# Two query steps at a time on the matmul engine, sums of probabilities in four column groups, and small copies moved to the scalar engine

## The diff under test

The matmul engine takes two steps at once: maxima, scores, scores, maxima, values, values. The two partial sums are no longer added on VectorE; both go to the product with ones, in four column groups of 32 columns and 256 queries (in the last pass of a layer, two groups as before). One reciprocal of 256 columns replaces two, and two DMA issues of ScalarE spread it over the partitions. Spreading the maxima and the cast of the transposed row move to ScalarE. GpSimd issues the second load of bias rows ahead of its first addition.

```diff
-                pe.wait_ge(added, 4 * (PASSES[0] * l + n + 1))
-                after(pe, recips_ready, 2 * (PASSES[0] * l + n))
-                for e in range(2):
-                    done = pe.matmul(ps[own[e], 7, :], ones[:, :], acc[:, e * HALF:(e + 1) * HALF], start=True, stop=True,
-                                     tile_position=(0, HD * e))
+                pe.wait_ge(added, 3 * (PASSES[0] * l + n + 1))
+                pe.wait_ge(added_even, 3 * (PASSES[0] * l + n + 1))
...
+                for part, first in ((acc, True), (acc_even, False)):
+                    if n == PASSES[l] - 1:
...
+                    else:
+                        for i in range(4):
+                            done = pe.matmul(ps[i * HW:(i + 1) * HW, 7, 0:QUARTER], ones[:, 0:HW],
+                                             part[:, i * QUARTER:(i + 1) * QUARTER], start=first, stop=not first,
+                                             tile_position=(0, i * HW))
...
+            def two_steps(l, n, u):
+                max_ahead(l, n, u)
+                scores_ahead(l, n, u)
+                scores_ahead(l, n, u + 1)
+                max_ahead(l, n, u + 1)
                 values(l, n, u)
-                if u == STEPS - 1:
+                values(l, n, u + 1)
+                if u + 2 == STEPS:
                     sums(l, n)
...
+            def spread_max(l, n):
+                act.wait_ge(max_taken, steps_before(l, n + 1))
+                after(act, row_turned, PASSES[0] * l + n)
+                copy(nmax_all[:, :].rearrange("p (v t) -> p v t", t=KEY_TILES),
+                     nmax[:, n % 2:n % 2 + 1, :].to_broadcast([P, SET, KEY_TILES])).then_inc(max_spread, 1)
+            def row_out(l, n):
...
+                copy(rowf[:, :], turned[:, :]).then_inc(row_ready, 1)
+            def spread_recips(l, n):
+                act.wait_ge(recips_ready, recips_before(l, n) + 1)
+                after(act, an_ready, PASSES[0] * l + n)
+                for half in range(2):
+                    rows = recip_quarters[half * HW:half * HW + HD + 1:HD, :].rearrange("e (o s) -> e o s", o=1)
+                    act.dma_start(recip[:, half * QUARTER:(half + 1) * QUARTER],
+                                  rows.to_broadcast([2, HD, QUARTER])).then_inc(recip_loaded, 16)
...
-                if u == STEPS - 1:
-                    dve.wait_ge(added, 4 * passes + 3)
-                    dve.wait_ge(added_even, 3 * (passes + 1))
-                    dve.tensor_tensor(acc, acc, acc_even, ALU.add).then_inc(added, 1)
...
-                dve.reciprocal(recip[:, cols], ps[:, 7, cols]).then_inc(recips_ready, 1)
+                dve.reciprocal(recip_quarters, ps[:, 7, 0:QUARTER]).then_inc(recips_ready, 1)
...
-                    add_even(l, n, 2)
                     pool.wait_ge(sc_done, steps_before(l, n) + 4)
                     load_bias_rows(pool, l, n, 3, bias_loaded[n % 2][1])
+                    add_even(l, n, 2)
                     add_even(l, n, 4)
```

More of the change, by code:

```diff
@@ L84, with recips_before @@
 ROWS_BY_ACT = range(2, P // HW)
-RECIPS_AT, NORMALISE_AT = (2, 4), 6
+RECIPS_AT, SPREAD_AT, NORMALISE_AT = 0, 1, 6
 def steps_before(l, n):
     return STEPS * (PASSES[0] * l + n)
+def recips_before(l, n):
+    return (PASSES[0] - 1) * l + n
 def use_of(l, n):
@@ L170, in two_layers @@
         recip = spare[:, 0, 0:HALF]
+        recip_quarters = spare[:, 0, HALF:HALF + QUARTER]
         taken = spare[:, 1, 0:HALF]
@@ L294, in two_layers @@
         recips_ready = sem("recips_ready")
+        recip_loaded = sem("recip_loaded")
+        last_recip = sem("last_recip")
         an_ready = sem("an_ready")
@@ L657, in sums, with scores_ahead @@
             def sums(l, n):
-                pe.wait_ge(added, 4 * (PASSES[0] * l + n + 1))
-                after(pe, recips_ready, 2 * (PASSES[0] * l + n))
-                for e in range(2):
-                    done = pe.matmul(ps[own[e], 7, :], ones[:, :], acc[:, e * HALF:(e + 1) * HALF], start=True, stop=True,
-                                     tile_position=(0, HD * e))
+                pe.wait_ge(added, 3 * (PASSES[0] * l + n + 1))
+                pe.wait_ge(added_even, 3 * (PASSES[0] * l + n + 1))
+                if n > 0:
+                    pe.wait_ge(recips_ready, recips_before(l, n))
+                else:
+                    after(pe, last_recip, 2 * l)
+                for part, first in ((acc, True), (acc_even, False)):
+                    if n == PASSES[l] - 1:
+                        for e in range(2):
+                            done = pe.matmul(ps[own[e], 7, :], ones[:, :], part[:, e * HALF:(e + 1) * HALF], start=first,
+                                             stop=not first, tile_position=(0, HD * e))
+                    else:
+                        for i in range(4):
+                            done = pe.matmul(ps[i * HW:(i + 1) * HW, 7, 0:QUARTER], ones[:, 0:HW],
+                                             part[:, i * QUARTER:(i + 1) * QUARTER], start=first, stop=not first,
+                                             tile_position=(0, i * HW))
                 done.then_inc(sums_done, 1)
-            def attention_step(l, n, u):
+            def scores_ahead(l, n, u):
                 ahead, v = n + (u + AHEAD) // STEPS, (u + AHEAD) % STEPS
@@ L672, in attention_step, with max_ahead @@
                     scores(l, ahead, v)
+            def max_ahead(l, n, u):
                 of = n + (1 if u < LATE else 2)
@@ L797, in _ @@
                 for n in range(PASSES[l]):
-                    for u in range(STEPS):
-                        attention_step(l, n, u)
+                    for u in range(0, STEPS, 2):
+                        two_steps(l, n, u)
                 pe.wait_ge(probs_ready, steps_before(l, PASSES[l]))
@@ L851, in exps @@
                     if u % 2:
-                        act.wait_ge(added, 4 * before + max(1, u // 2))
+                        act.wait_ge(added, 3 * before + max(1, u // 2))
                     else:
@@ L861, in take_out @@
                 copy(taken, ps[:, 6, :]).then_inc(out_taken, 1)
+            def spread_max(l, n):
[4 more added lines that the diff above has]
+            def row_out(l, n):
+                rows = PASSES[0] * l + n
+                act.wait_ge(row_turned, rows + 1)
+                if rows > 0:
+                    wait_for_row(act, (rows - 1) // PASSES[0], (rows - 1) % PASSES[0])
+                copy(rowf[:, :], turned[:, :]).then_inc(row_ready, 1)
[6 more added lines that the diff above has]
+                                  rows.to_broadcast([2, HD, QUARTER])).then_inc(recip_loaded, 16)
             def attn_high(l, c):
@@ L897, in attention_step @@
                     exps(l, ahead, v)
+                if n > 0 and u == SPREAD_AT:
+                    spread_recips(l, n - 1)
+                if u == LATE - 1 and n + 1 < PASSES[l]:
+                    spread_max(l, n + 1)
                 if u == LATE and n + 1 < PASSES[l]:
+                    row_out(l, n + 1)
                     load_row(act, l, n + 1, ROWS_BY_ACT, row_loaded_by_act)
@@ L947, in _ @@
                     if d == CT - 2:
+                        spread_max(l, 0)
+                        row_out(l, 0)
                         load_row(act, l, 0, ROWS_BY_ACT, row_loaded_by_act)
@@ L962, in _ @@
                 take_out(l, PASSES[l] - 1)
+                act.wait_ge(sums_done, PASSES[0] * l + PASSES[l])
                 act.wait_ge(an_ready, PASSES[0] * l + 5 * HALVES[l])
@@ L976, in max_take, with turn_row @@
                 dve.tensor_reduce(nmax[:, n % 2, j:j + 1], D(1) if spare and j % 2 else D(2), AX_X, ALU.max, negate=True).then_inc(max_taken, 1)
[L978 to L984, removed]
+            def turn_row(l, n):
                 rows = PASSES[0] * l + n
                 dve.wait_ge(max_spread, rows + 1)
+                after(dve, row_ready, rows)
                 dve.transpose(turned[:, :], nmax_all[:, :]).then_inc(row_turned, 1)
[L988 to L992, removed]
             def add(l, n, u):
@@ L1003, in add @@
                 else:
-                    dve.wait_ge(added, 4 * passes + u // 2 - 1)
+                    dve.wait_ge(added, 3 * passes + u // 2 - 1)
                     dve.tensor_tensor(acc, acc, probs[u], ALU.add).then_inc(added, 1)
-                if u == STEPS - 1:
-                    dve.wait_ge(added, 4 * passes + 3)
-                    dve.wait_ge(added_even, 3 * (passes + 1))
-                    dve.tensor_tensor(acc, acc, acc_even, ALU.add).then_inc(added, 1)
             def own_queries(l, n):
@@ L1013, in own_queries, with recips, normalise_last @@
                 return attn[:, p, g * HALF:(g + 1) * HALF]
-            def recips(l, n, i):
-                cols = slice(i * QUARTER, (i + 1) * QUARTER)
+            def recips(l, n):
                 dve.wait_ge(sums_done, PASSES[0] * l + n + 1)
-                after(dve, an_ready, PASSES[0] * l + n)
```

(39 more changed lines are left out.)

## The computation

```python
# x: (4, 32, 32, 768) float32; 12 heads of 64; S = 1024
qkv = gn(x) @ Wqkv (+ qkv_b in layer 1)
rel_h = einsum('bhwc,hkc->bhwk', q, Rh); rel_w = einsum('bhwc,wkc->bhwk', q, Rw)
scores = hd ** -0.5 * q @ k.T + rel_h[..., :, None] + rel_w[..., None, :]
out = softmax(scores) @ v
x = x + out @ Wproj + bproj
```

## Where the time went without the edit

| | before |
|---|---|
| time, median of 3 | 897.04 us |
| profiled execution, its own time | 895.41 us |
| its span on the slowest core | 893.6 us |
| PE busy | 788.2 us (88%) |
| DVE (VectorE) busy | 546.1 us (61%) |
| ACT (ScalarE) busy | 275.9 us (31%) |
| POOL (GpSimd) busy | 248.1 us (28%) |
| row maxima, L976, 144 of them | 1217 ns each |
| reciprocals, L1020, 36 of them | 1742 ns each |
| exponentials, L855, 144 of them | 1024 ns each |
| chain that ended last, by engine | PE 36%, DMA 20%, issue 19%, DVE 15% |

### Profiler output for the unedited kernel

The page is one execution under the profiler, slowest core; times in us unless marked ns, Lnnn a source line. Parts: engine busy times, 40 slices in busy tenths (PEclk is TensorE's granted clock), DMA queues, the critical chain, the costliest instruction groups (busy, mean ns, idle before and its releaser), DMA issues.

```text
span 893.6 us, 9493 instructions; the slowest of 8 cores (880.0 to 893.6 us)
## 1 busy us (share of the span) xinstructions
PE 788.2 (88%) x3688; PEld 517.4 (58%) x3688; DVE 546.1 (61%) x532; ACT 275.9 (31%) x295; POOL 248.1 (28%) x156
## 2 busy tenths in 40 slices
PE   0899998899989889898998789699999989889968
PEld 0787888895444334343443378488899834334336
DVE  4756522056768878786885934864222567778781
ACT  1522502204333333333334510423221233333520
POOL 0231001304333424342333610141021133324440
PEclk9999999899999999999998999799999999999979
DMA  7298798658565473748443442167872876767221
GB/s 215 63 254 208 207 305 224 165 142 238 153 181 161 115 229 100 221 128 224 118 124 119 147 142 78 53 178 204 282 237 78 204 220 203 237 200 220 76 83 70
DMA packets 64924, 152.01 MB, mean 170 GB/s; under 512 B 10320, under 2 KB 28880, under 8 KB 62928
## 3 DMA queue, kind: packets, MB, share of 16 engines
q1 hardware_dynamic: 60272, 146.39, 56.9%
q0 software_dynamic: 2880, 4.87, 2.0%
q10 hardware_dynamic: 1728, 0.15, 0.1%
HBM read 116.48 MB, written 35.13 MB: 170 GB/s over the span
## 4 chain that ended last, share of the span: by engine, by line
PE 36%; DMA 20%; issue 19%; DVE 15%; SPq 3%; POOL 3%; ACT 2%; ACTq 1%; DVEq 0%; POOLq 0%
DMA R<-r_scratch 9%; PE ps L587 7%; PE ps L588 6%; PE ps L589 6%; DVE nmax L976 5%; DMA q_scratch<-R 4%; PE ps L652 4%; PE ps L639 4%; PE ps L620 4%; PE ps L642 3%; DVE spare L1020 2%; DVE accs L1005 2%; POOL accs L1214 2%; SPq L400 2%; DMA k_scratch<-R 2%
## 5 line engine op out<-in xcount | busy, mean ns | idle before, releaser
L976 DVE TENSOR_REDUCE nmax<-ps 128x1 f32<-128x1024 f32 x144 | 175.2, 1217 | 155.3 <-PE ps L620 155.3
L587 PE MATMUL ps<-R 128*128 128x512 f32 (+1 forms) x648 | 227.0, 350 | 23.1 <-DVE R L1084 10.7
L588 PE MATMUL ps<-R 128*128 128x512 f32 (+1 forms) x648 | 225.3, 348 | 0.0
L589 PE MATMUL ps<-R 128*128 128x512 f32 (+1 forms) x648 | 224.9, 347 | 0.0
L855 ACT ACTIVATE R_float<-ps 128x1024 f32<-128x1024 f32 x144 | 147.1, 1024 | 249.7 <-PE ps L642 214.6
L652 PE MATMUL ps<-R_float,images 128*64 128x512 f32 x576 | 158.3, 631 | 0.0
L587 PEld LDWEIGHTS ps<-R 128*128 128x128 f32 x648 | 125.7, 194 | 44.3 <-issue 14.3
L1222 POOL TENSOR_TENSOR R<-wraw,R 128x1536 fp32r<-128x1536 f32 x21 | 78.0, 3722 | 209.7 <-ACT R L839 194.9
L588 PEld LDWEIGHTS ps<-R 128*128 128x128 f32 x648 | 125.6, 194 | 15.4
L589 PEld LDWEIGHTS ps<-R 128*128 128x128 f32 x648 | 125.5, 194 | 14.8
L639 PE MATMUL ps<-R 128*128 128x512 f32 x288 | 107.8, 456 | 22.9 <-DMA R<-r_scratch 17.4
(11 more groups left out here) (57 smaller groups left out, 531.9 us busy)
## 6 DMA issues: line engine op xcount, KB each, us to landing
R<-q_scratch SPq DMA_DIRECT2D x18, 1024.0 KB, 7.5
wraw<-in_wqkv SPq DMA_DIRECT2D x18, 768.0 KB, 8.9
R<-r_scratch SPq DMA_DIRECT2D x54, 256.0 KB, 7.3
k_scratch<-R SPq DMA_DIRECT2D x12, 1024.0 KB, 6.6
R<-k_scratch SPq DMA_DIRECT2D x24, 512.0 KB, 10.0
R<-q_scratch SPq DMA_DIRECT2D x18, 512.0 KB, 9.0
q_scratch<-R SPq DMA_DIRECT2D x12, 512.0 KB, 8.5
r_scratch<-R SPq DMA_DIRECT2D x24, 256.0 KB, 4.3
```

The source lines that it names most:

```text
L587: pe.matmul(out, a[0], b[0], start=first, stop=False)
L588: pe.matmul(out, a[0], b[1], start=False, stop=False)
L589: return pe.matmul(out, a[1], b[0], start=False, stop=last)
L976: dve.tensor_reduce(nmax[:, n % 2, j:j + 1], D(1) if spare and j % 2 else D(2), AX_X, ALU.max, negate=True).then_inc(max_taken, 1)
```

## Timing with the edit

Slower: a run takes 2.0% more time than it did.

The changed kernel is slower: two runs took 914.78 and 915.46 us against 896.98 us, the median of four runs of the kernel before, a ratio of 1.0201 (95% interval 1.0176 to 1.0225). The forecast was 843 us. Times here leave out runs in which a die ran at a lower clock, and since the second die did so in every run of the first four experiments and of the kernel before beside them, those are told by the slowest of cores 0 to 3 (908.0 us for the changed kernel, the median of its four runs).

The account below looks back on a forecast made before the run. The matmul engine sets attention's pace. Savings of 2.9 us in each of 6 passes without key loads and 3.5 us in 12 with them make 59 us; against 5 us of added cost, 843 us was predicted, range 822 to 870 us.

Parts of the forecast that it names:

- Against it stand 256 KB more of DMA a pass ...: 5 us.: Attention's added costs: more DMA, four or so short ScalarE jobs, a first maxima product following only the values; 5 us.
- The strongest way to the other side: Attention: scores wait for exponentials, or maxima row late behind ScalarE's issues; 4 us in 18 passes, near 910 us; slower 0.05.
- Changing between full-width products and float32 values happens half as often: Matmul engine in attention: fewer such changes save 0.25 us a pair of steps, 1.0 us a pass.
- The waits for VectorE nearly vanish (1.9 us a pass): Attention: VectorE loses an addition, a reciprocal and a spread, over 4 us a pass, saving 1.9 us of waits.
- Bias rows get little more time: Attention passes with key loads: of 2.5 us idle PE for bias rows and slow matmuls after, only 0.6 us goes.

Follow-up runs that it names:

- the first four experiments: Changed kernel without the spread 862.8 us, with row on GpSimd's queue 891.7, with single steps 910.9; kernel before with paired steps alone 871.9 (cores 0 to 3).

## Afterwards

### Why the prediction was wrong

**The main cause.** The kernel is slower because the new spread of reciprocals, two DMAs of 128 KB a pass, goes out on ScalarE's DMA queue ahead of two 4 KB pieces of the next row of maxima. In the pass from 364 to 401 us of the changed kernel's trace, in which SyncE's loads fill the DMA engines, the spread took 25 us to arrive, and the last piece behind it came no earlier. PE waited 56.5 us for the row where it had waited 5.4 us. Put into a kernel without a spread, two unused DMAs of that shape made it 927.5 us with half of the row on the same queue, and 874.0 us with the whole row on another. In the changed kernel itself the late spread has a second way to PE, through the normalisation that VectorE does with it: with the row alone moved to GpSimd's queue it took 891.7 us, and with no spread 862.8 us, where the changed kernel took 908.0 us (all on cores 0 to 3).

**"Against it stand 256 KB more of DMA a pass ...: 5 us." This is the step that failed.** The spread was priced by its bytes, and they are indeed cheap: unused, and with the row elsewhere, it cost at most some 8 us. In the changed kernel it cost 45 us (908.0 against 862.8 us). It had to be priced by when it arrives, by what stands behind it in its queue and by what waits for it. In that pass the row is made 6 us before PE wants it; its pieces landed 12.1 us after their issue on ScalarE's queue and 4.1 us on GpSimd's, in the same pass. By the Trainium skill, page "DMA: Bandwidth & Descriptors", section "Queues, rings and completion order", each DMA engine takes the descriptors of one queue in order and turns between queues packet by packet; the two landing times agree.

**"The strongest way to the other side" named a late row, but not what makes it late, and spread its price wrongly.** It had the row come too late behind ScalarE's issues, by about 4 us in each of 18 passes, and ended near 910 us. It said nothing of a queue and left this out of the sum. In that pass the row was ready as early as before, 6.0 us ahead of its use where it had been about 5.5 us (cast at 423.63 us, wanted at 429.08 us). What hurt was transport: 7.6 to 14.4 us in the four passes of layer 0 with both key loads and a spread, 2.8 to 3.9 us in three later ones, and no wait in the others. Why key loads of layer 1 cost no more than 3.9 us stays open. The total fell near that 910 us only by coincidence.

**"Changing between full-width products and float32 values happens half as often": right, and put rather low.** It was put at 0.25 us a pair of steps, 18 us in all. An undisturbed pair in the changed kernel took 4.81 us, from 364.93 to 369.74 us, where two steps took 5.20 us before: 0.39 us a pair, and an estimated 28 us if all 72 pairs were undisturbed. They are not: pairs alone made the kernel before 21.7 us faster (871.9 against 893.6 us). On core 1 PE then waited less for bias rows (4.1 us, 17.4 us before) and more for maxima (34.8 us, 20.4 us before).

**"The waits for VectorE nearly vanish (1.9 us a pass)": too high.** Over 18 passes that is 34 us, and PE's waits for the maxima were 20.4 us in all before the change. They fell to 9.5 us in the changed kernel and, with everything but the spread and its quarter sums, to 12.9 us. VectorE did lose about 87 us of work in the changed kernel: the additions of the two sums (28.2 us), 16 of 36 reciprocals (27.9 us), the spread of maxima and the cast (31.2 us). But it was busy only 35 us less, most of the difference because its additions of probabilities now meet GpSimd's:

```profile
L1055 DVE TENSOR_TENSOR accs<-accs,R_float 128x1024 f32<-128x1024 f32 x36 | 69.7, 1935 | 18.0 <-ACT R_float L882 17.7
L1052 DVE TENSOR_TENSOR accs<-R_float 128x1024 f32<-128x1024 f32 x18 | 38.7, 2150 | 0.0
```

These took 1309 and 1215 ns before, 69.0 us in all, and 108.4 us now. So even without its fault the change would have missed the 54 us that were forecast: the nearest kernel, without the spread and with both reciprocals on VectorE, gains 31 us (862.8 against 893.6 us).

**The sum roughly closes.** On cores 0 to 3, 31 us are gained without the spread. PE's waits for the row, 9.0 us at most there, are 56.0 to 58.4 us in the changed kernel, some 50 us more. That gives 19 us of loss; 14 us were measured on these cores (908.0 against 893.6 us) and 18 us over all eight.

**"Bias rows get little more time": roughly right.** PE waited 11.1 us for them in the changed kernel, 17.4 us before. The pass with key loads of 27.7 us, though, which the forecast took twelve times, was one of the long ones: others took from 25.3 us.

**The clock.** The two score products after the 11.5 us stall took 1.19 us instead of 0.73. The granted clock in 4 us windows (columns: length, then busy us of PE, PEld, DVE, ACT and POOL, then PEclk, DMA share, GB/s) was at its lower level, 1.2 of 2.4 GHz, after PE had gone idle:

```profile
384.00:388.00 4.00, 0.00 (x0) 0.00 (x0) 3.29 (x2) 0.00 (x0) 1.08 (x1) 0.65 0.95 286
388.00:392.00 4.00, 0.00 (x0) 0.00 (x0) 0.00 (x0) 0.00 (x0) 0.00 (x0) 0.50 0.80 225
392.00:396.00 4.00, 1.39 (x3) 1.16 (x4) 0.69 (x1) 0.00 (x0) 0.00 (x0) 0.50 0.05 17
```

Over the whole span it was 0.944 on that core; the kernel before had 0.969.

### What to carry to other kernels

Before a DMA is added, list what the same engine issues after it and when that is needed: a 4 KB transfer with 6 us to spare, behind 256 KB of small packets, cost far more here than the 256 KB did, and no more than 2.9 us in any pass without key loads beside it. A late transfer also holds up whatever its waiting engine has next in order, so look there too. And work moved off a loaded engine is worth what its waits were, not what its busy time was.

### What the hardware showed that was not expected

- **The issuer of two small DMAs a pass decided 53 us.** The Trainium skill, page "DMA: Bandwidth & Descriptors", section "Issuing engines are not separate DMA queues", says that issuing from several engines only saves the sequencer's time to initiate, as all run on the same DMA engines. Here the measurement differs, 874.0 against 927.5 us with an unused spread: what stands ahead in a queue counts.
- **Issues behind a backlog take long.** ScalarE's two issues of row pieces took 4.40 us at 377.10 us, while the spread before them was still under way, and the longest single one of the run took 7.25 us, where 0.61 us is the median; the exponential whose scores were done at 378.89 us began at 381.63 us, 0.13 us after the issues ended.
- **VectorE's additions lose to GpSimd's.** GpSimd's addition ran from 368.32 to 370.70 us; VectorE's, begun in the middle of it, ended 1.1 us after it:

```profile
368.32 2.38 POOL L1265 TENSOR_TENSOR accs<-R_float 128x1024 f32<-128x1024 f32 x1
...
369.58 2.21 DVE L1052 TENSOR_TENSOR accs<-R_float 128x1024 f32<-128x1024 f32 x1
```

  The Trainium skill, page "SBUF — State Buffer", section "Who interferes with whom", has a VectorE instruction with two SBUF inputs contend with a GpSimd one that reads SBUF, and calls the ports that they share an exclusive lock; the trace agrees, 2.21 us where 1.2 us was usual before.
- **A tiny copy can be dear on VectorE.** The copy of 128x32 values averaged 1551 ns on VectorE over the whole kernel before, beside 181 ns for the cast of as many, and 225 ns on ScalarE after.
- **Four column groups pay.** Both accumulators went through the product with ones in 1.07 us in four groups of 256 columns, and, in the kernel without the spread, in 1.89 us in two groups of 512.
